# Attention block on one core: row maxima transposed in fp32 and split into two bf16 parts behind the transpose

**Profiler page.** The page is one execution under the profiler, slowest core; times in us unless marked ns, Lnnn a source line. Parts: engine busy times, 40 slices in busy tenths (PEclk is TensorE's granted clock), DMA queues, the critical chain, the costliest instruction groups (busy, mean ns, idle before and its releaser), DMA issues. The chain is left out here.

```text
span 392.4 us, 13341 instructions
## 1 busy us (share of the span) xinstructions
PE 320.7 (82%) x4170; PEld 263.3 (67%) x4170; DVE 292.4 (75%) x739; ACT 216.1 (55%) x511; POOL 270.2 (69%) x636
## 2 busy tenths in 40 slices
PE   4256888887878788788888788888777899999996
PEld 0034567666666666676676666666556899999996
DVE  4568787988889888898888888988955654555552
ACT  3122567675666656676766567667546534443442
POOL 4265868777777767778777778764566677777760
PEclk9998699999999999999999999999989999999999
DMA  6560111211122013121111111201121555554642
GB/s 175 150 166 6 23 27 30 45 26 26 25 41 28 24 24 31 35 28 24 26 43 24 24 24 40 29 9 21 38 40 33 102 115 107 108 100 106 110 83 45
DMA packets 30745, 21.19 MB, mean 54 GB/s; under 512 B 4479, under 2 KB 30401, under 8 KB 30722
## 3 DMA queue, kind: packets, MB, share of 16 engines
q1 hardware_dynamic: 30722, 20.91, 27.1%
HBM read 18.16 MB, written 2.47 MB: 53 GB/s over the span
## 5 line engine op out<-in xcount | busy, mean ns | idle before, releaser
L549 ACT ACTIVATE P<-bank 128x512 f32<-128x512 f32 x128 | 73.4, 601 | 36.3 <-PE bank L1009 36.3
L708 DVE TENSOR_REDUCE mx<-bank 128x4 f32<-128x512 f32 x128 | 82.0, 681 | 13.1 <-PE bank L982 12.4
L418 POOL TENSOR_SCALAR_AFFINE_SELECT P<-P 128x512 f32<-128x512 f32 x128 | 78.7, 636 | 9.8 <-ACT P L549 8.9
L612 ACT ACTIVATE hT<-bank,b1c 128x256 f32<-128x256 f32 (+1 forms) x80 | 36.6, 474 | 48.1 <-PE bank L1132 47.9
L373 POOL TENSOR_TENSOR ts<-tn,bcm 128x144 f32<-128x144 f32 x64 | 31.7, 496 | 43.6 <-DMA bcm<-modulation 41.0
L954 PE MATMUL bank<-identb,stack 128*128 128x128 bf16 x512 | 41.5, 227 | 19.8 <-POOL stack L409 18.7
L1025 PE MATMUL bank<-P,vx 128*10 128x128 f32 x1024 | 35.1, 277 | 19.5 <-DVE gated L758 18.2
L954 PEld LDWEIGHTS bank<-identb,stack 128*128 128x128 bf16 x512 | 31.7, 101 | 27.8 <-POOL stack L409 26.3
L733 DVE COPY qkT<-bank 128x1024 bf16<-128x1024 bf16 x64 | 43.5, 679 | 3.6 <-PE bank L954 3.4
L558 ACT COPY ctxT<-bank 128x512 f32<-128x512 f32 x32 | 18.7, 584 | 46.1 <-PE bank L1025 42.9
L406 POOL TENSOR_SCALAR stack<-resid 128x288 bf16<-128x288 f32 x32 | 14.6, 456 | 40.9 <-DVE resid L699 40.8
(11 more groups left out here) (124 smaller groups left out, 835.5 us busy)
## 6 DMA issues: line engine op xcount, KB each, us to landing
bcm<-modulation SPq DMA_DIRECT2D x64, 144.0 KB, 3.4
bcg<-modulation SPq DMA_DIRECT2D x64, 72.0 KB, 3.1
xr<-in_x SPq DMA_DIRECT2D x4, 576.0 KB, 5.9
out<-xr SPq DMA_DIRECT2D x16, 144.0 KB, 2.7
qkT<-mT SPq DMA_DIRECT2D x128, 2.0 KB
w<-in_L_cond_W SPq DMA_DIRECT2D x2, 288.0 KB
wa_a<-in_L_cond_Wa SPq DMA_DIRECT2D x1, 432.0 KB
modulation<-mod SPq DMA_DIRECT2D x2, 54.0 KB, 2.6
```

Of the source, the lines that this page charges most:

```text
L418: g.affine_select(out=part, in_=part, compare_op=ALU.is_ge, fill=0.0, base=0, pattern=[[0, HH // 2], [1, 128]], channel_multiplier=-1).the ...
L549: a.activation(P[h][:, n * HH // 2:(n + 1) * HH // 2, :], bank[ST_BANK[n]][:, :].rearrange("p (h t) -> p h t", t=128), ACT.Exp, scale=SCAL ...
L612: a.activation(hT[q][0:n, c, :], bank[H_BANK[c]][0:n, 0:256], ACT.Silu, bias=b1c[0:n, c:c + 1]).then_inc(s["silu_done"], 1)
L708: v.tensor_reduce(mx[:, h, n * HH // 2:(n + 1) * HH // 2], bank[k][:, :].rearrange("p (h t) -> p h t", t=128), AX.X, ALU.max)\
```

**Timings so far.**

| what | value |
|---|---|
| median of 3 runs | 397.54 us (393.78 to 398.79) |
| the profiled execution's time | 394.11 us |
| its span | 392.4 us, granted TensorE clock 0.981 |
| TensorE matmul busy | 320.7 us (82%) |
| VectorE busy | 292.4 us (75%) |
| GpSimd busy | 270.2 us (69%) |
| ScalarE busy | 216.1 us (55%) |

**Task.**

```python
mod = silu(c) @ Wa + ba
sh_msa, sc_msa, g_msa, sh_mlp, sc_mlp, g_mlp = split(mod, 6, axis=1)
x = x + g_msa[:, None, :] * attn(ln(x) * (1 + sc_msa[:, None, :]) + sh_msa[:, None, :])
x = x + g_mlp[:, None, :] * mlp(ln(x) * (1 + sc_mlp[:, None, :]) + sh_mlp[:, None, :])

def attn(x):                       # causal, B=32, T=128, H=16, HD=9
    q, k, v = heads(x @ Wq), heads(x @ Wk), heads(x @ Wv)
    scores = where(mask, -inf, q @ k.T / sqrt(HD))
    return merge(softmax(scores) @ v) @ Wp + bp
def mlp(x):                        # hidden width 576
    return silu(x @ W1 + b1) @ W2 + b2
```

**Patch.** The maxima `mx` (128 x 8, fp32) go to TensorE's transpose as they are, against the fp32 identity. ScalarE copies the transposed 8 x 128 block from PSUM to a bf16 tile, the high part, and VectorE subtracts that tile from the block in PSUM into a second bf16 tile, the low part. The two tiles are placed by separate DMAs, one row each. Both halves share one slot in PSUM. The transpose of the first half moves ahead of `context_back` and `front_qkv` on TensorE, its copy ahead of `evacuate_back` on ScalarE, and VectorE's low part of the second half to the start of the next step.

```diff
--- before.py
+++ after.py
@@ -68,10 +68,6 @@
 
             offset, step = slots(q, k)
             return view(stack[p], offset, [[step, 2], [HS, H], [1, HD]])
-
-        def mm_part(h, w):
-
-            return mm[h][:, 0:2 * HH].rearrange("p (n w c) -> p n w c", n=2, w=2)[:, :, w, :]
 
         def high_slots(p, side):
 
@@ -136,8 +132,8 @@
         qkT = [sb(f"qkT{u}", [128, 2, HH, 128], BF16) for u in range(4)]
         mx = sb("mx", [128, 2, HH])
 
-        mm = [sb(f"mm{h}", [128, 128], BF16) for h in range(2)]
-        mT = [sb(f"mT{h}", [2 * HH, 128], BF16) for h in range(2)]
+        mT_hi = [sb(f"mT_hi{h}", [HH, 128], BF16) for h in range(2)]
+        mT_lo = [sb(f"mT_lo{h}", [HH, 128], BF16) for h in range(2)]
         P = [sb(f"P{h}", [128, HH, 128]) for h in range(2)]
         ctxT = sb("ctxT", [128, 4, 128])
         rden = sb("rden", [128, H])
@@ -155,7 +151,7 @@
         H_BANK = (2, 3, 4, 2, 3)
 
 
-        m_slot = [bank[B_XT][:, 384 + 64 * h:448 + 64 * h].bitcast(BF16) for h in range(2)]
+        m_slot = bank[B_XT][0:HH, 384:512]
 
         s = {n: sem(n) for n in (
             "x_in0 x_in1 x_in2 x_in3 cond_in wa_in wqkv_in w1_in wp_in w2_in b1_in "
@@ -164,7 +160,7 @@
             "stats moments ve_ready sd_ready nchain norm_ready "
             "t_ready scaled ym_ready yhi_ready y_ready xT_done yT_ready qkv_done qk_high v_ready resid_ready "
             "mid_ready stack_ready qT_done kT_done qTev kTev "
-            "s_done max_done mhi mm_ready mT_done mT_ev m_placed0 m_placed1 st_done exp_done p_ready pv_done "
+            "s_done max_done mT_done mT_high mT_ev m_placed0 m_placed1 st_done exp_done p_ready pv_done "
             "ctxT_ev tok_done rden_ready ctxn_ready back_done back_ev wp_done gated_read x1_ready stats2 "
             "bc2_in0 bc2_in1 t2_ready scaled2 ym2_ready yhi2_ready y2_ready xT2_done yT2_ready w1_done silu_done w2_done "
             "gated2_ready result_ready").split()}
@@ -247,9 +243,10 @@
                 sp.wait_ge(s["mT_ev"], 2 * b + h + 1)
                 for n in range(2):
 
-                    r = 64 * n + M_ROW
-                    sp.dma_start(qkT[u][r:r + 2, 0, h * HH // 2:(h + 1) * HH // 2, :],
-                                 mT[h][n * HH:(n + 1) * HH, :]).then_inc(s[f"m_placed{h}"], 16)
+                    for w, part in enumerate((mT_hi, mT_lo)):
+                        r = 64 * n + M_ROW + w
+                        sp.dma_start(qkT[u][r:r + 1, 0, h * HH // 2:(h + 1) * HH // 2, :],
+                                     part[h][n * HH // 2:(n + 1) * HH // 2, :]).then_inc(s[f"m_placed{h}"], 16)
 
 
             def load2(j, t):
@@ -535,9 +532,9 @@
             def evacuate_mT(i, u, h):
                 b, p = 4 * i + u, u % 2
                 act.wait_ge(s["mT_done"], 2 * b + h + 1)
-                if due(32 * b):
-                    act.wait_ge(s[f"m_placed{h}"], 32 * b)
-                a.copy(mT[h][:, :], m_slot[h][0:2 * HH, :]).then_inc(s["mT_ev"], 1)
+                if due(64 * b):
+                    act.wait_ge(s[f"m_placed{h}"], 64 * b)
+                a.copy(mT_hi[h][:, :], m_slot).then_inc(s["mT_high"], 1)
 
             def exponentials(i, u, h, n):
 
@@ -587,12 +584,12 @@
                     normalize1(*later(i, u, 4))
                 if behind >= 1:
                     exponentials(*later(i, u, -1), 1, 0)
+                if more >= 0:
+                    evacuate_mT(i, u, 0)
                 if behind >= 2:
                     evacuate_back(*later(i, u, -2))
                 if behind >= 1:
                     exponentials(*later(i, u, -1), 1, 1)
-                if more >= 0:
-                    evacuate_mT(i, u, 0)
                 if more >= 2:
                     evacuate_qkv(*later(i, u, 2))
                 if more >= 0:
@@ -635,8 +632,6 @@
 
                 v.memset(view(stack[p], M_ROW, [[HS, H], [1, HS - M_ROW]]), 0.0)
                 v.memset(view(stack[p], H * HS + M_ROW, [[HS, H], [1, HS - M_ROW]]), -1.0)
-            for h in range(2):
-                v.memset(mm[h][:, :], 0.0)
             v.memset(bank[B_CTX][:, :], 0.0).then_inc(s["vconsts"], 1)
 
             def first_statistics(n):
@@ -703,27 +698,19 @@
             def maxima(i, u, h):
 
                 b, p = 4 * i + u, u % 2
+                if due(2 * b + h - 1):
+                    dve.wait_ge(s["mT_done"], 2 * b + h - 1)
                 for n, k in enumerate(S_BANK):
                     dve.wait_ge(s["s_done"], 4 * b + 2 * h + n + 1)
                     v.tensor_reduce(mx[:, h, n * HH // 2:(n + 1) * HH // 2],
                                     bank[k][:, :].rearrange("p (h t) -> p h t", t=128), AX.X, ALU.max)\
                         .then_inc(s["max_done"], 1)
 
-            def maxima_high(i, u, h):
-
-                b, p = 4 * i + u, u % 2
-                dve.wait_ge(s["max_done"], 4 * b + 2 * h + 2)
-                if due(2 * b + h - 1):
-                    dve.wait_ge(s["mT_done"], 2 * b + h - 1)
-                v.tensor_copy(mm_part(h, 0), mx[:, h, :].rearrange("p (n c) -> p n c", n=2))\
-                    .then_inc(s["mhi"], 1)
-
             def maxima_low(i, u, h):
 
                 b, p = 4 * i + u, u % 2
-                dve.wait_ge(s["mhi"], 2 * b + h + 1)
-                v.tensor_tensor(mm_part(h, 1), mx[:, h, :].rearrange("p (n c) -> p n c", n=2),
-                                mm_part(h, 0), ALU.subtract).then_inc(s["mm_ready"], 1)
+                dve.wait_ge(s["mT_high"], 2 * b + h + 1)
+                v.tensor_tensor(mT_lo[h][:, :], m_slot, mT_hi[h][:, :], ALU.subtract).then_inc(s["mT_ev"], 1)
 
             def evacuate_T(i, u, w):
                 b, p = 4 * i + u, u % 2
@@ -814,23 +801,20 @@
                                   bank[t][:, 0:384].rearrange("p (c t) -> p c t", c=3)).then_inc(s["yT2_ready"], 1)
 
             def step(i, u, behind, more):
+                if behind >= 1:
+                    maxima_low(*later(i, u, -1), 1)
                 if more >= 1:
                     residuals(*later(i, u, 1))
                 if more >= 0:
                     maxima(i, u, 0)
-                    maxima_high(i, u, 0)
                 if behind >= 2:
                     invert_sums(*later(i, u, -2))
-                if more >= 0:
-                    maxima_low(i, u, 0)
-                if behind >= 2:
                     divide(*later(i, u, -2))
                 if more >= 1:
                     evacuate_T(*later(i, u, 1), 0)
                 if more >= 0:
                     maxima(i, u, 1)
-                    maxima_high(i, u, 1)
-                    maxima_low(i, u, 1)
+                    maxima_low(i, u, 0)
                 if more < 0:
                     evacuate_y2(0, 0)
                 if more >= 1:
@@ -987,19 +971,19 @@
             def transpose_m(i, u, h, front):
 
                 b, p = 4 * i + u, u % 2
-                pe.wait_ge(s["mm_ready"], 2 * b + h + 1)
+                pe.wait_ge(s["max_done"], 4 * b + 2 * h + 2)
                 if h == 0:
 
                     pe.wait_ge(s["yT_ready"], b + 4 if front else NB)
                 else:
 
                     pe.wait_ge(s["mT_ev"], 2 * b + 1)
-                tr(m_slot[h], mm[h][:, :], identb[:, :]).then_inc(s["mT_done"], 1)
+                tr(m_slot, mx[:, h, :], identf[:, :]).then_inc(s["mT_done"], 1)
 
             def scores_by_key(i, u, h):
 
                 b, p = 4 * i + u, u % 2
-                pe.wait_ge(s[f"m_placed{h}"], 32 * b + 32)
+                pe.wait_ge(s[f"m_placed{h}"], 64 * b + 64)
                 last_exp = 4 * b + 2 * h
                 if due(last_exp):
                     pe.wait_ge(s["exp_done"], last_exp)
@@ -1087,11 +1071,11 @@
                 scores_by_query(i, u, 1)
                 if behind >= 1:
                     scores_by_key(*one, 1)
+                transpose_m(i, u, 0, more >= 3)
                 if behind >= 2:
                     context_back(*two)
                 if more >= 2:
                     front_qkv(*later(i, u, 2))
-                transpose_m(i, u, 0, more >= 3)
                 if more >= 1:
                     front_T(*later(i, u, 1), 1)
                 if behind >= 2:
```

**Predicted.** The sync queue and VectorE's tail were taken as close to setting the step. A later modulation row, less VectorE's relief, adds 0.7 us over 30 steps, 21 us more: 418 us, range 398 to 438.

**After the run.** Change in run time: +4.7%.

The changed kernel took 416.23 us (median of 4 runs, 413.78 to 416.89) against 397.75 us before (median of 4 runs, 393.78 to 398.79): 18.5 us more, a ratio of 1.0473 with a 95% interval of 1.0389 to 1.0556. Times here are medians of all runs of a kernel, while ratios and their intervals are taken from its fast runs alone, so a ratio can differ a little from the quotient of two medians.

A forecast was written before the change was run, and what follows sets the result against it.

The forecast's parts named there:

- the number of placements: Sync queue, attention steps: placements go from four to eight, occupying it 2.7 to 5.2 us of a 7.7 us step.
- The price of one issue: Sync queue: 0.65 us per placement, or the modulation row's 0.34 us if halving the bytes made it as cheap.
- How it reaches the time: Modulation row behind the placements goes out 1.2 to 2.8 us later, delaying the next step's selects and weighing of V.
- The net forecast: Per attention step: 0.3 to 1.1 us more, or 0.7 over 30 steps, 21 us in all.
- the share: A step pays about half the modulation row's delay, 0.6 to 1.4 us, since the effect returns to the queue one step on.
- the sum: Attention steps: row delay's cost of 0.6 to 1.4 us a step, less 0.3 us for VectorE.
- VectorE's relief: VectorE: 35 us gained, mostly ahead of a copy that waits anyway; at most 0.3 us a step, 10 us in all.
- The late low part: VectorE, second half: low part made about 1 us later, behind the statistics, helping delay the modulation row.

**Why the prediction was right.**

The forecast was slower, 418 us in a range of 398 to 438; measured were 416.23 us, against 397.75 us before. What it named as the reason, more DMA issues on the sync engine's queue and a modulation row that goes out behind them, is what the runs show. But some of its sizes were too large and one way in which the issues cost time was missing, so that the total came out within 2 us is in part luck.

- **The main cause is the number of placements,** the DMAs that put the transposed maxima into the query operand. The forecast put the loss on the sync engine's queue: placing high and low rows by separate DMAs makes eight issues a step in place of four. With the kernel before changed in nothing but that, the time went from 396.63 to 415.42 us (+18.8 us); the whole change went from 397.75 to 416.23 us (+18.5 us). With the whole change but four placements, the kernel took 389.42 us.
- **The price of one issue.** It was left between 0.65 us and 0.34 us, the latter if half the bytes made it as cheap as the modulation row. Measured: 573 ns for 1 KB, 617 ns for the 2 KB before (0.675 us with the gaps, by the 2.70 us of four, a little more than the 0.65 us that the forecast took), 340 ns for the 144 KB row. Halving the bytes saved 7%, so eight cost nearly twice four: 5.0 us of queue a step against 2.7 us.
- **How it reaches the time.** The forecast was that the row goes out 1.2 to 2.8 us later (its own terms, 0 to 2.5 us more of queue and about 1 us for a later low part, would give 1.0 to 3.5), holds GpSimd, and comes round over two steps, so that a step pays half of it. In the profiles the row went out 2.3 us later after the first placement (5.20 against 2.91 us), and a step grew from 7.95 us (the forecast took 7.7) to 8.68 us, by 0.73 us; by the medians it was 0.60 us (18.5 us over 31 steps). The net forecast was 0.7, but the share was a quarter to a third of the delay, not half. With each row loaded one step earlier, the changed kernel fell by 22.2 us, from 416.23 to 394.06 us, and the kernel before by 10.5 us, from 396.63 to 386.16 us: the row carries 11.7 us of the loss, not all of it. The way back was partly another one: the traced chain goes on from the late multiply through GpSimd's selects and its splits of the next step into TensorE's transposes, by GpSimd's own program order, and not only through the end of the weighing.
- **What the sum left out.** The placed rows are late themselves. TensorE's matmuls and weight loads idled 2.7 us for them before and 21 us after (counted together, so that one wait can count twice). With the row loaded a step earlier they idled 37.5 us, and the changed kernel, at 394.06 us, was still 7.9 us slower than the old one with the early row. With four placements and the early row it took 382.95 us and the idle time was 1.0 us. The sum put this at nothing; both ways start at the same queue, and this one made up for what the row's share fell short of.
- **VectorE's relief.** It was taken as 35 us of busy time, worth at most 10 us at the tail of the steps, with the one new subtraction put at 0.3 us, for which no row was given; it measured 268 ns. 37 us of small operations went (54.2 to 17.2 us). With eight placements nothing of it shows: the change at 416.23 us and the kernel before with eight placements at 415.42 us are alike. With four placements, the change was worth 7.2 us. With the row early in both kernels it was worth only 2 to 3 us (382.95 against 386.16 us, timed on two occasions on which the kernel before differed by 1.1 us), which lies within the spread of the runs. How much of this is VectorE's is not shown: the new order of work and cheaper placements (510 to 518 ns each against 617 ns) go with it.
- **The late low part mattered little.** The forecast had the row held up also by the second half's low part, made about 1 us later. With eight placements the queue was often still issuing the first half when the part was ready, and waited little where it was not: over 24 steps of the changed kernel it stood 0.24 us in the mean between the halves, 0.61 us at most. With four it did stand free, 1.6 us in the step traced, and the kernel was faster than before all the same. Whether a small cost of the late part hides a small gain from VectorE, the runs do not separate.

The Trainium skill's page "Perfetto Trace Analysis", section "What 'DMA-bound' means", counts the issuing sequencer among the limits, to be seen by a track that is solid with DMA slices. Here it set the time while busy for about 5.3 us of an 8.68 us step (eight times 573 ns, 340 and 330 ns): not solid, but in the chain, because a row needed soon stood behind it. The same page, section "DMA Optimizations", says that splitting DMAs may let the whole complete sooner where the DMA engines are mostly idle. In the steps of the kernel before with eight placements the DMA engines were busy 15% of the time (60 to 290 us), and the split cost 18.8 us: here the measurement does not bear that out, since what ran short was the queue's time to issue.

**What to carry to other kernels.**

Count DMA issues per step and queue, and multiply them by the traced time of one issue, not by bytes: splitting a small transfer in two nearly doubled its price on the queue here (2.7 to 5.0 us a step). Then look at what stands behind them in program order and how soon it is needed: loading a row one step earlier took 10.5 us off this kernel unchanged, and 22.2 us off it with the queue fuller. Ask the same of the small transfers themselves, since the engine that waits for them can lose time too. Work taken off an engine counts only where that engine ends the wait: the change took 27 us of work off VectorE, and with the queue full nothing of it showed in the time.

**What the runs showed of the hardware.**

The time that the issue of a DMA takes on the sync queue did not follow its bytes: 144 KB to 128 partitions took 340 ns, 2 KB from 8 partitions into 2 neighbouring rows 617 ns, 1 KB from 4 partitions into one row 573 ns, and 2 KB from 8 partitions into two rows that lie 64 partitions apart 510 to 518 ns. The lines of the three placements, in this order (ns min/median/max):

```profile
L251 SPq DMA_DIRECT2D qkT<-mT x128: 602/617/761, 40.6 to 288.4; - x128
...
L248 SPq DMA_DIRECT2D qkT<-mT_lo x128: 572/573/626, 41.2 to 310.2; - x128
...
L246 SPq DMA_DIRECT2D qkT<-mT_lo x64: 501/510/560, 40.9 to 278.0; - x64
```

Why the last one is cheaper than the same bytes into neighbouring rows was not tried.
